# Row maxima of two heads in 64-row tiles of TensorE, read 1024 columns at a time, with value matmuls two groups late

**Trace summary.** One profiled execution on the slowest core, in us unless ns is written; L12 is line 12 of the kernel. 1 busy time (PEld: TensorE's weight loads), 2 busy tenths in 40 slices (PEclk: granted clock), 3 DMA queues, 4 the chain that ended last, 5 costly groups with the idle time before them and its releaser, 6 DMA issues. The chain is left out here.

```text
span 1760.7 us, 36982 instructions
## 1 busy us (share of the span) xinstructions
PE 1628.9 (93%) x10112; PEld 678.3 (39%) x10112; DVE 1373.4 (78%) x3158; ACT 1161.3 (66%) x2360; POOL 307.5 (17%) x781
## 2 busy tenths in 40 slices
PE   6499999999999899866699999999999999998998
PEld 3234443444443377631132333233323333322666
DVE  6598887878887378876688888788888888861787
ACT  4427766767767777660177776677667776778776
POOL 5613332323333201150020000000000000000110
PEclk9789999999999999985599999999999999999999
DMA  6421211111110000087411212122212111100000
GB/s 192 123 67 31 57 31 47 41 39 50 31 54 6 1 1 0 1 117 121 83 16 24 26 26 27 29 29 29 29 31 28 24 25 22 19 2 1 13 18 18
DMA packets 94840, 67.48 MB, mean 38 GB/s; under 512 B 59012, under 2 KB 81668, under 8 KB 92036
## 3 DMA queue, kind: packets, MB, share of 16 engines
q1 hardware_dynamic: 94640, 65.09, 18.8%
HBM read 47.50 MB, written 17.56 MB: 37 GB/s over the span
## 5 line engine op out<-in xcount | busy, mean ns | idle before, releaser
L1078 DVE TENSOR_REDUCE ab_maxima<-ab_psA 128x1 f32<-128x512 f32 x1024 | 640.4, 683 | 116.8 <-PE ab_psA L1137 115.5
L1046 ACT ACTIVATE ab_weights<-ab_psB 128x512 f32<-128x512 f32 x1024 | 537.1, 605 | 273.0 <-PE ab_psB L1179 269.1
L1046 ACT ACTIVATE aa_weights<-aa_psB 128x512 f32<-128x512 f32 (+3 forms) x768 | 329.3, 497 | 174.4 <-PE aa_psB L1179 171.1
L1078 DVE TENSOR_REDUCE aa_maxima<-aa_psA 128x1 f32<-128x512 f32 (+3 forms) x608 | 368.2, 656 | 90.0 <-PE aa_psA L1140 52.5
L1137 PE MATMUL ab_psA<-K,Q 96*128 96x512 bf16 x1024 | 407.5, 399 | 23.6 <-DMA K<-k_parts_b 22.3
L1179 PE MATMUL ab_psB<-Q,K 99*128 99x512 bf16 x1024 | 383.6, 384 | 20.8 <-DMA Q<-max_rows_dram 16.0
L1199 PE MATMUL ab_psO<-ab_weights,ab_values 128*9 128x512 f32 x2048 | 269.5, 596 | 2.7 <-ACT ab_out_T L1030 1.3
L1137 PE MATMUL aa_psA<-K,Q 96*128 96x512 bf16 (+3 forms) x768 | 239.5, 339 | 22.8 <-DMA K<-k_parts_a 20.1
L1179 PE MATMUL aa_psB<-Q,K 99*128 99x512 bf16 (+3 forms) x768 | 222.0, 331 | 5.9 <-issue 5.5
L1179 PEld LDWEIGHTS ab_psB<-Q,K 99*128 99x128 bf16 x1024 | 98.7, 98 | 321.8 <-ACT ab_weights L1046 214.4
L997 POOL TENSOR_SCALAR_AFFINE_SELECT aa_weights<-aa_weights 128x128 f32<-128x128 f32 x512 | 144.1, 292 | 304.0 <-ACT aa_weights L1046 296.3
(11 more groups left out here) (146 smaller groups left out, 1442.2 us busy)
## 6 DMA issues: line engine op xcount, KB each, us to landing
Q<-q_parts_a SPq DMA_DIRECT2D x48, 192.0 KB
K<-k_parts_a SPq DMA_DIRECT2D x48, 192.0 KB
Q<-q_parts_b SPq DMA_DIRECT2D x144, 64.0 KB
K<-k_parts_b SPq DMA_DIRECT2D x144, 64.0 KB
q_parts_a<-qk_split SPq DMA_DIRECT2D x24, 128.0 KB, 2.3
k_parts_a<-qk_split SPq DMA_DIRECT2D x24, 128.0 KB, 2.3
q_parts_b<-qk_split SPq DMA_DIRECT2D x24, 128.0 KB, 2.7
k_parts_b<-qk_split SPq DMA_DIRECT2D x24, 128.0 KB, 3.1
```

Of the source, the lines that this page charges most:

```text
L1046: act.activation(weights[:, unit % (QUAD * WEIGHT_GROUPS), 0:n], psB[:, unit % SCORE_SLOTS, 0:n], ACT.Exp, scale=SCALE).then_inc(exp_done, 1)
L1078: dve.tensor_reduce(maxima[:, s].rearrange("p (j t) h -> p j t h", t=KB)[:, j:j + heads, qt, half:half + 1], bank[:, 0:heads * n].rearrang ...
```

**Timings so far.**

| | before |
|---|---|
| time, median of 3 (lowest to highest) | 1767.02 us (1764.77 to 1768.07) |
| profiled execution, span | 1760.7 us |
| PE busy | 1628.9 us (93%) |
| DVE busy | 1373.4 us (78%) |
| ACT busy | 1161.3 us (66%) |
| POOL busy | 307.5 us (17%) |

**Task.**

```python
def _L0_attn_a_ref(x, w_qkv, w_proj):
    ...
    q = q * cos + _rotate_half(q) * sin
    k = k * cos + _rotate_half(k) * sin
    att = jnp.einsum('bhtd,bhsd->bhts', q, k) * scale
    att = jnp.where(causal, att, jnp.finfo(att.dtype).min)
    att = jax.nn.softmax(att, axis=-1)
    y = jnp.einsum('bhts,bhsd->bhtd', att, v)
    ...
def _L0_attn_b_ref(x, wq, bq, wk, bk, wv, bv, wo, bo, rot_cos, rot_sin):
    ...
    scores = jnp.einsum('bhqd,bhkd->bhqk', q, k) / np.float32(np.sqrt(d))
    p = jax.nn.softmax(scores, axis=-1)
    o = jnp.einsum('bhqk,bhkd->bhqd', p, v)
    ...
x = L0_attn_a_x
x = x + _L0_attn_a_ref(_layernorm(x, axis=-1), ...)
x = x + _L0_ffn_ref(_layernorm(x, axis=-1), ...)
x = x + _L0_attn_b_ref(_layernorm(x, axis=-1), ...)
x = x + _L0_ffn_ref(_layernorm(x, axis=-1), ...)
```

**Modification.** For the row maxima, a quad's four heads are two pairs, e = 0 and e = 1. The products of a head of e = 0 stay in rows 0 to 71, and those of e = 1 are put at rows 64 to 127 and 0 to 7, so that the row-maximum matmuls read rows 0 to 63 for one head and rows 64 to 127 for the other (eight of the nine products) and write two banks. VectorE reads both banks with one instruction, 128x1024 where it read 128x512. `psA` has two slots of two banks (four), `psB` three, `psO` one. In the causal attention the mask is written first, for all heads of a bank at once. Every load of Q and K is cut in two, and unused rows are filled by GpSimd and VectorE at the start. Value matmuls come two groups late, ahead of the scores, and `weights` has room for four groups instead of two.

```diff
+PAIRS = QUAD // 2
+HALF_ROWS = P // 2
+MAX_PRODUCTS = HALF_ROWS // D
 MROW = 96
-KROWS = MROW + PARTS
-QUAD = 4
+MAX_ROW = (MROW, 32)
+SCORE_ROWS = (MROW + PARTS, P)
...
-SCORE_SLOTS = 4
-WEIGHT_GROUPS = 2
-MAX_SLOTS = 3
+SCORE_SLOTS = 3
+WEIGHT_GROUPS = 4
+LATE = 2
+MAX_SLOTS = 2
...
+def product_row(e, n):
+    if e == 0:
+        return n * D
+    return HALF_ROWS + n * D if n < MAX_PRODUCTS else (n - MAX_PRODUCTS) * D
...
 def load_quad(sp, Q, K, qk_parts, loaded, causal, b, q):
...
+    for e in range(2):
+        for i in range(PARTS):
...
+            for j in range(PARTS):
+                row = product_row(e, PARTS * i + j)
+                rows = slice(row, row + D)
+                for buf, part in ((Q[q], qk_parts[0][i]), (K[q], qk_parts[1][j])):
+                    src = part.rearrange("h (d g) t -> d h (g t)", d=D)[
+                        :, bass.ds(b * HEADS + QUAD * q + PAIRS * e, PAIRS), :]
+                    sp.dma_start(heads_of(buf, rows, e).rearrange("p (x t) -> p x t", t=T), src).then_inc(loaded[q], 16)
...
@@ max_units
-            heads = min(QUAD, CHUNK // n) if n != 3 * P else 1
-            for j in range(0, QUAD, heads):
-                units.append((j, heads, qt, half, n, causal and CHUNK * half + n == keys))
+            pairs = PAIRS if n * PAIRS <= CHUNK else 1
+            for x in range(0, PAIRS, pairs):
+                units.append((x, pairs, qt, half, n, causal and CHUNK * half + n == keys))
@@ quad_steps
     for g, (h, kb) in enumerate(groups):
+
+        if g >= LATE:
+            steps.append(("weigh", g - LATE, 0))
+        elif previous:
+            steps.append(("weigh", len(groups) + g - LATE, 1))
         for j in range(QUAD):
...
-        if g >= 1:
-            steps.append(("weigh",) + groups[g - 1] + (0,))
-        elif previous:
-            steps.append(("weigh",) + groups[-1] + (1,))
@@ attend
-        psA = psum("psA", [P, MAX_SLOTS, CHUNK])
+        psA = psum("psA", [P, MAX_SLOTS, 2, CHUNK])
...
@@ attend, scalar
+                    if unit == QUAD * (G_HALF + LATE - 1):
+                        copy_out(rnd, b, r, 0, 0)
+                    if unit == QUAD * (LATE - 1) and rnd.base:
+                        copy_out(rnd, b, r, 1, 1)
                     act.wait_ge(b_ready, b * (QUADS * U) + (r * U + unit + 1))
...
-                    if unit == QUAD * (G_HALF + 1):
-                        copy_out(rnd, b, r, 0, 0)
-                    if unit == QUAD and rnd.base:
-                        copy_out(rnd, b, r, 1, 1)
@@ attend, vector
-                        dve.tensor_reduce(
-                            maxima[:, s].rearrange("p (j t) h -> p j t h", t=KB)[:, j:j + heads, qt, half:half + 1],
-                            bank[:, 0:heads * n].rearrange("p (j n) -> p j n", n=n), AX.X, ALU.max
-                        ).then_inc(a_free, 1)
+                        to = maxima[:, s].rearrange("p (e x t) h -> p x e t h", e=2, t=KB)[
+                            :, x:x + pairs, :, qt, half:half + 1]
+                        of = slot[:, :, 0:pairs * n].rearrange("p e (x n) -> p x e n", n=n)
+                        if pairs == 1:
+                            to, of = to[:, 0], of[:, 0]
+                        dve.tensor_reduce(to, of, AX.X, ALU.max).then_inc(a_free, 1)
@@ attend, tensor
-                        for jj in range(heads):
-                            to = bank[:, jj * n:(jj + 1) * n]
-                            mm = pe.matmul(to, span(Q[q], MROW, j + jj, P * qt, P),
-                                           span(K[q], MROW, j + jj, CHUNK * half, n), start=True, stop=not diagonal)
-                            if diagonal:
-                                mm = pe.matmul(to[:, n - P:n], ident_bf, mask, start=False, stop=True)
+                        if diagonal:
+
+                            for e in range(2):
+                                pe.matmul(slot[:, e, 0:pairs * n].rearrange("p (x n) -> p x n", n=n)[:, :, n - P:n],
+                                          ident_bf, mask.unsqueeze(1).broadcast_to([P, pairs, P]),
+                                          start=True, stop=False, skip_group_check=True)
+                        for xx in range(pairs):
+                            for e in range(2):
+                                rows, j = slice(HALF_ROWS * e, HALF_ROWS * (e + 1)), PAIRS * e + x + xx
+                                mm = pe.matmul(slot[:, e, xx * n:(xx + 1) * n], span(Q[q], rows, j, P * qt, P),
+                                               span(K[q], rows, j, CHUNK * half, n),
+                                               start=not diagonal and xx == 0, stop=xx == pairs - 1,
+                                               skip_group_check=True)
...
+        def pad_zeros(pool):
+
+            for q in range(QUADS):
+                pool.memset(pad(Q[q], slice(0, HALF_ROWS), 1).bitcast(F32), 0.0).then_inc(padded, 1)
+                pool.memset(pad(K[q], slice(0, MAX_ROW[1]), 1).bitcast(F32), 0.0).then_inc(padded, 1)
```

More of the change, by code:

```diff
@@ L28 @@
 PRODUCTS = PARTS * PARTS * D
+QUAD = 4
+PAIRS = QUAD // 2
+HALF_ROWS = P // 2
+MAX_PRODUCTS = HALF_ROWS // D
 MROW = 96
-KROWS = MROW + PARTS
-QUAD = 4
+MAX_ROW = (MROW, 32)
+SCORE_ROWS = (MROW + PARTS, P)
+ONES = float(np.array([0x3F803F80], np.uint32).view(np.float32)[0])
 QUADS = HEADS // QUAD
@@ L150 @@
 STORES = 16 * 2 * PARTS
-def load_quad(sp, Q, K, qk_parts, loaded, causal, b, q):
[L156 to L168, removed]
+def product_row(e, n):
+    if e == 0:
+        return n * D
+    return HALF_ROWS + n * D if n < MAX_PRODUCTS else (n - MAX_PRODUCTS) * D
@@ new lines, in heads_of, with product_runs @@
+def heads_of(buf, rows, e):
+    return buf[rows, e * PAIRS * T:(e + 1) * PAIRS * T]
+def product_runs(e, i):
+    split = MAX_PRODUCTS - PARTS * i
+    return [(0, split), (split, PARTS)] if e and 0 < split < PARTS else [(0, PARTS)]
+LOADS_CAUSAL = 2 * sum(len(product_runs(e, i)) for e in range(2) for i in range(PARTS))
+LOADS_FULL = 2 * 2 * PARTS * PARTS
+def load_quad(sp, Q, K, qk_parts, loaded, causal, b, q):
+    for e in range(2):
+        for i in range(PARTS):
+            if causal:
+                for j0, j1 in product_runs(e, i):
+                    row = product_row(e, PARTS * i + j0)
+                    rows = slice(row, row + (j1 - j0) * D)
+                    q_src, k_src = [
+                        part[:, :, bass.ds(b, 1), QUAD * q + PAIRS * e:QUAD * q + PAIRS * (e + 1), :]
+                        for part in qk_parts]
+                    sp.dma_start(heads_of(Q[q], rows, e), q_src[i:i + 1].rearrange("r d b h t -> r d (b h t)")
+                                 .broadcast_to([j1 - j0, D, PAIRS * T])).then_inc(loaded[q], 16)
+                    sp.dma_start(heads_of(K[q], rows, e), k_src[j0:j1].rearrange("r d b h t -> (r d) (b h t)")
+                                 ).then_inc(loaded[q], 16)
+                continue
+            for j in range(PARTS):
[5 more added lines that the diff above has]
+                    sp.dma_start(heads_of(buf, rows, e).rearrange("p (x t) -> p x t", t=T), src).then_inc(loaded[q], 16)
@@ L171, in project @@
 def project(nc, outer, name, X, norm, W, V, qk_parts, parts, stored, ident, early, arrivals={}, load_inputs=None,
-            before=None, weights_ready=None, after=None):
+            before=None, weights_ready=None, after=None, first_pool=None, first_dve=None):
     rope = "q_turned" in W
@@ L261, in _ @@
         def _(pool):
+            if first_pool is not None:
+                first_pool(pool)
             for k in first_chunks:
@@ L336, in _ @@
         def _(dve):
+            if first_dve is not None:
+                first_dve(dve)
             if rope:
@@ L745, in quad_steps @@
     for u in units:
-        at.append(at[-1] + u[1] * u[4] + 40)
+        at.append(at[-1] + 2 * u[1] * u[4] + 80)
     at = [x / at[-1] for x in at]
@@ L762, in quad_steps @@
                 steps.append(("turn_max", 1))
-            if previous and s == 9:
+            if previous and s == 10:
                 steps.append(("turn_out", 1, 1))
[L765 to L769, removed]
+            if project and s in (15, 17):
+                steps.append(("turn_batch", (s - 15) // 2))
+            if project and s in (21, 23):
+                steps.append(("project", (s - 21) // 2))
+            if s == first_half + 10:
                 steps.append(("turn_out", 0, 0))
-        if g >= 1:
-            steps.append(("weigh",) + groups[g - 1] + (0,))
-        elif previous:
-            steps.append(("weigh",) + groups[-1] + (1,))
     assert not following and (turn_at is None or turn_at < QUAD * len(groups))
@@ L847, in attend @@
         next_stats, next_root, next_invert, next_centre, next_scale = next_norm[4:]
-        NLOAD = 2 * PARTS * (1 if causal else PARTS)
+        NLOAD = LOADS_CAUSAL if causal else LOADS_FULL
         set_up = sem("set_up")
@@ L875, in attend @@
         DIAG = QUAD * KB
```

(82 more changed lines are left out.)

**Effect.** Change in run time: +2.3%.

The changed kernel takes 1808.30 us (1805.18 to 1809.89), median of four, against 1765.89 us before, also of four: ratio 1.0234, 95% interval 1.0205 to 1.0262. It is slower by 42 us, and the time lies just above the range that was forecast.

A forecast was written before the change was run, and what follows sets the result against it. TensorE was taken to bound the unmasked attention's groups. From 1767 us, 36 came off for 256 shorter groups and 8 were added for loads and padding: 1739 us, range 1665 to 1805.

The forecast's parts named there:

- TensorE still decides: Unmasked attention: VectorE's two wide reads stay below 2.49 us, so TensorE sets a group's time, about 2.69 us.
- The gain of the tiles: Unmasked attention: two row-maximum matmuls at once save two slots of 0.22 us, 0.44 us in a group.
- The price of a change of shape: Unmasked attention: three more changes of array shape per group, at 0.1 us each, give back 0.3 us.
- The forecast of a group: Unmasked attention: a group takes about 2.69 us instead of 2.83, 0.14 us less, over 256 groups 36 us.
- The smaller loads: Start of each attention: twice as many, smaller loads stretch it; 8 us more for both and the padding.
- The causal attention: 40 changes of shape per quad, some 4 us, about what half the row-maximum columns save; counted as nothing.
- The strongest way to slower: Both attentions: two PSUM slots and cold weight loads make a change cost 0.2 us; 1815 us; slower overall given 0.33.
- The late value matmuls: Value matmuls issued later: claimed to remove no wait seen in the profile rows; no time counted.

**Why the prediction was wrong.**

**The main cause.** 1739 us was forecast, 28 us less than before; the kernel took 1808.3 us, 42 us more. The row-maximum units became so wide that TensorE and VectorE wait for each other over two PSUM slots. With the row-maximum matmuls put back on the whole array and all else of the change kept, the kernel took 1858.6 us, 5.1% (4.9 to 5.3) more than before. The kernel before with PSUM alone divided as in the change (four banks for row maxima, three for scores, one for values), in narrow units, took 0.6% more (0.3 to 0.9). So about 4.5%, some 80 us, come with the wide units and with what else of the change the whole-array kernel keeps. A wide unit fills two banks by matmuls in a row, VectorE holds them for one read of 1.2 us, there are only two such slots, and the small transposes take one whole slot each. That the holding matters was shown directly: with VectorE's reads cut to a quarter the changed kernel fell by 44 us, from 1808.3 to 1764.6 us. With ScalarE's reads halved as well, so that the three score banks came free sooner, it fell by another 31 us, to 1733.7 us. On the whole array the two shortened reads took the kernel from 5.1% to 0.8% above the kernel before (1858.6 to 1778.4 us); in the two stretches of scores two thirds of that gain lay ahead of matmuls into wide slots and one third ahead of scores. In the changed kernel's unmasked attention the loss lies in the 55 of 254 groups (four scores, four row maxima and the value matmuls) that hold a transpose too (3.34 us before, 3.60 us after, 3.16 us with VectorE's reads cut); the others take 2.80 us in all three. The kernel before was not run with shortened reads; TensorE stood without work for only 17 us in its two stretches. The 64-row tiles by themselves are a gain, 47 to 50 us in the changed kernel and 45 to 52 us (one run each, on two chips) where both reads are short. As 80 us for the wide units and 11 us for the division are both taken from the run without tiles, their sum less the gain of the tiles gives the measured 42 us by construction and is no further proof.

**Where the forecast broke.** It set out from the kernel before, where TensorE was never idle in a group, shortened TensorE's work there, and concluded that TensorE still decides, since VectorE's two reads stay below the group's 2.69 us. The busy times were right: VectorE needs 2.36 us in a group. What fell is the step from "less busy than the group is long" to "nobody waits for it". TensorE works through a fixed list; when it comes to a unit whose slot VectorE still reads, all behind that unit stand still too. In the kernel with the matmuls back on the whole array, whose trace has no missing records of scores, TensorE's time without work rose from 8.5 to 38.1 us in the causal attention and from 8.9 to 35.4 us in the other, 56 us in all; with the first part of each wait, which the record of the matmul ahead of it covers, the two stretches became 95 us longer. The forecast had no term for it: of the 0.14 us that it took off each group, the groups without a transpose kept nothing on the mean (2.80 us before and after).

The Trainium skill, "TensorEngine Tiling (Array Packing)", section "PSUM Bottleneck", says that tiling speeds up TensorE but not the emptying of PSUM, and that after a fourfold speedup the copy out of PSUM may become the bottleneck. This case agrees in that shorter reads of PSUM gave 44 us back, with a refinement: VectorE was busy for 588 of 761 us in the unmasked attention, 77%, and in the kernel before, where TensorE hardly waited, for 616 of 745 us, 83%. So it was the time that a slot is held, with only two of them, and not the rate of the engine that bound.

**The gain of the tiles: right.** Two 64-row matmuls into two banks take 0.32 us together with the change of shape, where one whole-array matmul takes 0.22 us. By columns the tiles save an estimated 170 us: half of 18432 columns in a causal quad and of 32768 in an unmasked one, for 16 quads each, at 0.213 us for 512 (one column a cycle at 2.4 GHz; such matmuls in a row start 0.215 us apart at the least).

**The price of a change of shape: right in size, and nearly the whole gain.** 0.1 us each was forecast from one change. Over the changes into and out of the 64-row tiles in the changed kernel, at a granted clock of 1.00, the medians are 107 to 116 ns (from the first matmul of one shape to the first of the next, less the columns at 2.4 GHz). The plan has 59 changes in a causal quad and 81 in an unmasked one, where it had 24 and 32: (35 + 49) x 16 x 0.11 = 148 us. Two kernels that differ in the tiles alone, both with shortened reads, came out 28 us apart in the two stretches of scores, where 170 - 148 = 22 was worked out. With free changes it would have been 170. (The first of the 16 quads has its row maxima ahead of the stretches, so 15/16 of both terms belong there: 159 less 139, 20 us.) The Trainium skill, "TensorEngine Tiling (Array Packing)", section "Key Properties", says that a change of tiling mode drains TensorE. The trace agrees in that each change costs 107 to 116 ns.

**The forecast of a group: right without the waits.** 2.69 us was forecast for a group of the unmasked attention. With both reads shortened a group takes 2.70 us, so the 2.69 us were those of a kernel that never waits for PSUM. That this kernel's 1733.7 us are within 6 us of the forecast 1739 us is luck in part. Its unmasked stretch is 28 us shorter where 36 was forecast, its causal stretch 11.6 us longer where nothing was, and the rest 12 us shorter where 8 us more was forecast.

**The smaller loads: 8 us forecast, not seen.** In the changed kernel TensorE waits 20.4 us for K ahead of the unmasked attention (22.3 before) and 16.6 us ahead of the causal one (20.1 before). All that lies outside the two stretches of scores became 11 us shorter, most of it at the start of the unmasked attention, where the first scores wait 6.1 instead of 16.0 us for the maxima to come back from memory. Why that wait is shorter was not tested.

**The causal attention: counted as nothing, and the greatest loss.** It lost 42.4 us and the unmasked attention 16.0. Its columns saved (61 us) and its changes (35 x 16 x 0.11 = 62 us) do cancel, as forecast: with both reads short, the tiles changed its stretch by 3.4 us. The waits were left out. Shorter reads of VectorE gave 23.3 us back there and shorter reads of ScalarE 7.5 us more; the last 11.6 us remained. In narrow units, PSUM divided as in the change alone cost it 12.8 us (in an execution 7 us above that run's median), and the unmasked attention 1.4 us, so the remainder may be that of the division; this was not tested apart.

**The strongest way to slower.** 1815 us was named, within 7 us of the outcome, with two slots for the row maxima as part of its reason. But it priced them as a dearer change of shape, 0.2 us. The changes cost what was forecast; the waits came on top. The nearness of the number is luck.

**The late value matmuls: no effect on the order.** Before, the value matmuls of a group followed the scores of the next group; now they stand ahead of the scores of the group after that. That is the same place in TensorE's list. What is new is room for four groups of weights instead of two.

**Open.** The kernel with the matmuls back on the whole array also contains the halved loads, the mask written first, the moved transposes and the larger room for weights. What part of the 80 us is theirs was not separated. With both reads shortened that kernel was 0.8% (one run) above the kernel before, of which the division alone costs 0.6%, so that little is left for them, unless the shorter reads hide it.

**What to carry to other kernels.**

Doubling the size of a unit at the same number of banks halves the number of slots, and with an engine that works through a fixed list that is paid in waits although both engines keep idle time: look at who ends the idle time on both sides, not at busy shares. Count the changes of array shape in the list before cutting TensorE into tiles; at 0.1 us each, a pair of 512-column matmuls that needs two changes saves hardly anything. To find out which of several waits binds, shorten one reader at a time and see how much of the time comes back.

**What was not expected of the hardware.**

A run of four score matmuls on three banks stalls even where ScalarE's exponential was cut to half its columns: the fourth weight load came 0.94 us after the first matmul of the run began (1203.26 to 1204.20). ScalarE had been idle for 1.53 us, its first exponential began 0.51 us after the start of the matmul (1203.77) and takes 0.38 us. The way from a matmul through the exponential and back is what binds there, more than the exponential's own length.

The granted clock in the causal attention was 0.99 before and 0.97 in the changed kernel, a mixture of 2.4 GHz and short falls to 1.2 GHz; with VectorE's reads shortened it was 0.99 again. Two falls begin in that stretch before and six in the changed kernel, and shortly ahead of each of the six TensorE had stood without work for 1.1 to 2.5 us. In that attention it stood without work for at least 30 us in the changed kernel (44.1 less some 10 of matmuls without a record) instead of 8.5. What the falls add to the waits there, an estimated 0.02 x 518 = 10 us if all of the missing clock is lost time, was not tested apart.
